# A new order of work inside latent attention, and a one-column silu in delta attention

## The edit

On TensorE, ScalarE and VectorE the steps of an iteration are put into another order, and so are those of the drain; the steps themselves stay. The memset of lpad stands ahead of the loop and no longer behind it. In delta attention ScalarE does a silu of one column of a constant into a new buffer, after the second exponential of a head and ahead of its fourth first tap.

```diff
+        early = sb("early", [P, 1])
...
                         exp(a, 0)
                         exp(a, 1)
+                        act.activation(early[:], env.c("ident")[:, 0:1], ACT.Silu)
                         tap0(a, 3)
... TensorE, the loop
                     queries(i, 0, 1)
+                    if j >= 0:
+                        scores(j, 1)
+                        turn(j, 0, 0)
                     if j >= 1:
                         outputs(j - 1, 3)
-                    if j >= 0:
-                        scores(j, 1)
                     queries(i, 0, 2)
                     if j >= 0:
-                        turn(j, 0, 0)
+                        turn(j, 0, 1)
                     queries(i, 1, 0)
                     if j >= 0:
-                        turn(j, 0, 1)
                         scores(j, 2)
                     queries(i, 1, 1)
+                    queries(i, 1, 2)
                     if j >= 0:
-                        attend(j, 0)
                         turn(j, 1, 0)
                     latent_queries(i, 0)
                     if j >= 0:
+                        scores(j, 3)
+                        attend(j, 0)
                         turn(j, 1, 1)
-                    queries(i, 1, 2)
-                    if j >= 0:
-                        attend(j, 1)
-                        scores(j, 3)
-                        turn(j, 2, 0)
                     latent_queries(i, 1)
                     if j >= 0:
+                        turn(j, 2, 0)
+                        attend(j, 1)
                         turn(j, 2, 1)
                         outputs(j, 0)
-                        attend(j, 2)
-                        outputs(j, 1)
-                    if i + 1 < PAIRS:
+                    if i < LAST:
                         absorb(i + 1)
                     if j >= 0:
+                        outputs(j, 1)
                         turn(j, 3, 0)
-                    if i + 1 < PAIRS:
+                        attend(j, 2)
+                        turn(j, 3, 1)
+                    if i < LAST:
                         output_weights(i + 1)
                     if j >= 0:
-                        turn(j, 3, 1)
                         attend(j, 3)
... ScalarE, the loop
                         exp(j, 0)
+                        copy_eT(j, 0, 0)
                         exp(j, 1)
-                        copy_eT(j, 0, 0)
                         copy_eT(j, 0, 1)
...
                         copy_eT(j, 2, 1)
-                    if i + 1 < PAIRS:
-                        copy_absorbed(i + 1)
-                    if j >= 0:
                         copy_eT(j, 3, 0)
                         copy_eT(j, 3, 1)
+                    if i < LAST:
+                        copy_absorbed(i + 1)
... VectorE, the loop
                     rope(i, 0, 0)
                     if j >= 1:
                         add(j - 1, 2)
+                    if j >= 0:
+                        norm(j, 0)
+                        maximum(j, 1)
                     rope(i, 0, 1)
                     if j >= 1:
                         add(j - 1, 3)
+                    rope(i, 0, 2)
                     if j >= 0:
-                        norm(j, 0)
-                        maximum(j, 1)
-                    rope(i, 0, 2)
+                        norm(j, 1)
                     rope(i, 1, 0)
                     if j >= 0:
-                        norm(j, 1)
                         maximum(j, 2)
                     rope(i, 1, 1)
                     rope(i, 1, 2)
                     if j >= 0:
+                        maximum(j, 3)
                         norm(j, 2)
-                        maximum(j, 3)
... TensorE, the drain
+                scores(LAST, 0)
+                scores(LAST, 1)
                 outputs(LAST - 1, 2)
-                scores(LAST, 0)
-                outputs(LAST - 1, 3)
-                scores(LAST, 1)
+                scores(LAST, 2)
                 turn(LAST, 0, 0)
                 turn(LAST, 0, 1)
-                scores(LAST, 2)
+                scores(LAST, 3)
                 attend(LAST, 0)
                 turn(LAST, 1, 0)
                 turn(LAST, 1, 1)
-                scores(LAST, 3)
+                outputs(LAST - 1, 3)
                 attend(LAST, 1)
                 turn(LAST, 2, 0)
+                outputs(LAST, 0)
                 turn(LAST, 2, 1)
-                outputs(LAST, 0)
+                turn(LAST, 3, 0)
+                outputs(LAST, 1)
                 attend(LAST, 2)
-                outputs(LAST, 1)
-                turn(LAST, 3, 0)
                 turn(LAST, 3, 1)
```

More of the change, by code:

```diff
@@ L2812, in _ @@
                 exp(LAST, 3)
-                for b in (2, 3):
-                    copy_eT(LAST, b, 0)
-                    copy_eT(LAST, b, 1)
+                copy_eT(LAST, 2, 0)
+                copy_eT(LAST, 2, 1)
+                copy_eT(LAST, 3, 0)
+                copy_eT(LAST, 3, 1)
                 def copy_y(n, m):
@@ L2935, in chain @@
                     dve.wait_ge(step, count[0])
+                chain(dve.memset(lpad[:], NEG))
                 dve.wait_ge(sim_summed, 1)
@@ L3106, in normalise_out @@
                     dve.tensor_scalar(env.x[:, t, :], env.x[:, t, :], o_mv[:, t, 0:1], o_rstd[:, t:t + 1], ALU.subtract, ALU.mult).then_inc(o_normed, 1)
-                chain(dve.memset(lpad[:], NEG))
                 maximum(LAST, 0)
-                add(LAST - 1, 2)
                 maximum(LAST, 1)
-                add(LAST - 1, 3)
                 norm(LAST, 0)
@@ L3115, in _ @@
                 norm(LAST, 1)
+                add(LAST - 1, 2)
                 maximum(LAST, 3)
+                norm(LAST, 2)
+                add(LAST - 1, 3)
                 copy_cx(LAST, 0)
-                norm(LAST, 2)
+                norm(LAST, 3)
                 add(LAST, 0)
@@ L3121, in _ @@
                 x_stats(1)
-                norm(LAST, 3)
                 add(LAST, 1)
```

## The computation

```python
# latent attention: 16 heads, latent width 64
q_hk = (hidden_q @ Wq.T).reshape(Bv, Sv, H, K)
q_big = jnp.einsum('bshk,hkq->bshq', q_hk, w_kc_q)
q_big = _apply_rope(q_big, sin_q, cos_q)
kv_r = _apply_rope(kv_c, sin_k[None], cos_k[None])
q_r = jnp.einsum('bshq,hqr->bhsr', q_big, W_qr)
k_r = jnp.einsum('bld,hdr->bhlr', kv_r, W_kr)
scores = jnp.einsum('bhsr,bhlr->bhsl', q_r, k_r)
attn = jax.nn.softmax(scores, axis=-1)
ctx_c = jnp.einsum('bhsl,bld->bhsd', attn, kv_r)
ctx_lat = jnp.einsum('bhsd,hkd->bhsk', ctx_c, w_kc_kv)
return ctx_lat.transpose(0, 2, 1, 3).reshape(Bv, Sv, H * K) @ Wo.T

# delta attention, the part with the silu
q, k, v = (silu(short_conv(hidden_states @ W)) for W in (Wq, Wk, Wv))
```

## The kernel as it stood

| What | Before |
| --- | --- |
| time, median of 3 | 1564.4 us (1560.39 to 1571.42) |
| profiled execution: its time, its span | 1560.39 us, 1558.6 us |
| busy: PE, DVE, ACT, POOL | 1295.6, 833.0, 540.4, 515.3 us |
| mean granted TensorE clock | 0.899 |
| PE queries (L2433), x192 | 93.8 us, first 942.0, last 1258.0 us |
| ACT exp (L2771), x128 | 59.0 us |
| DVE norm (L2917), x128 | 53.4 us |

### Profiler output for the unedited kernel

How to read it: one execution, slowest core, us unless ns; L and a number is a source line. 1 busy time by engine, 2 the same in 40 slices (tenths; PEclk the granted TensorE clock), 3 DMA queues, 4 the chain that set the end, 5 groups by cost and what they waited for, 6 DMA issues and landing times. The chain is left out here.

```text
span 1558.6 us, 24915 instructions
## 1 busy us (share of the span) xinstructions
PE 1295.6 (83%) x9098; PEld 843.0 (54%) x9098; DVE 833.0 (53%) x1815; ACT 540.4 (35%) x1236; POOL 515.3 (33%) x596
## 2 busy tenths in 40 slices
PE   7999998343936788999999938888888877999998
PEld 4876966222523446667677824444444434444477
DVE  5365363562376667676653263565656546363433
ACT  4474562210223766566652211333232333100000
POOL 4363452406342675575571012111111111140000
PEclk9999998656876899999996767999999999999999
DMA  4000002924862011222112011000002000654100
GB/s 134 19 20 13 20 13 88 294 74 98 221 220 69 15 26 35 35 36 32 30 24 32 2 31 42 21 9 25 24 24 85 0 1 6 190 165 125 51 4 24
DMA packets 169048, 92.68 MB, mean 59 GB/s; under 512 B 91441, under 2 KB 161945, under 8 KB 168817
## 3 DMA queue, kind: packets, MB, share of 16 engines
q1 hardware_dynamic: 160784, 74.42, 18.5%
q0 software_dynamic: 4496, 13.33, 3.0%
q10 hardware_dynamic: 3664, 3.55, 0.7%
HBM read 76.82 MB, written 15.79 MB: 59 GB/s over the span
## 5 line engine op out<-in xcount | busy, mean ns | idle before, releaser
L2638 PE MATMUL la_banks<-la_xe,la_f_w 128*128 128x512 f32 x348 | 153.1, 598 | 3.5 <-DVE la_xe L3040 3.5
L3204 POOL TENSOR_TENSOR la_area<-la_area 128x512 f32<-128x512 f32 x48 | 60.5, 1274 | 262.7 <-DVE la_area L2897 200.0
L1956 DVE SCALAR_TENSOR_TENSOR dh_front<-dh_pj,df_conv,dh_front 128x510 f32<-128x510 f32 x144 | 107.4, 746 | 71.7 <-ACT dh_front L1696 68.1
L2638 PEld LDWEIGHTS la_banks<-la_xe,la_f_w 128*128 128x128 f32 x348 | 66.0, 192 | 84.7 <-issue 84.6
L2771 ACT ACTIVATE la_area<-la_banks,la_nmax 128x256 f32<-128x256 f32 x128 | 59.0, 473 | 145.7 <-DVE la_nmax L2906 145.7
L2433 PE MATMUL la_banks<-xT,la_area 128*128 128x512 f32 x192 | 93.8, 616 | 0.6 <-ACT la_area L2755 0.6
L337 POOL TENSOR_TENSOR wa_qkT<-wa_t_cos,wa_t_sin 128x512 f32<-128x512 f32 x40 | 50.8, 1271 | 98.7 <-DVE wa_t_sin L312 98.7
L3040 DVE TENSOR_TENSOR la_xe<-xT,la_area 128x1024 f32<-128x1024 f32 x29 | 52.5, 1828 | 56.5 <-PE la_banks L2638 49.8
L2475 PE MATMUL la_banks<-const,la_area 128*128 128x128 f32 x256 | 41.9, 291 | 46.6 <-DVE la_area L2917 31.1
L341 POOL TENSOR_TENSOR wa_masked<-wa_probs,const 128x384 f32<-128x384 f32 x64 | 63.7, 1000 | 29.9 <-ACT wa_probs L358 29.9
L2475 PEld LDWEIGHTS la_banks<-const,la_area 128*128 128x128 f32 x256 | 29.3, 146 | 77.1 <-DVE la_area L2917 41.8
(11 more groups left out here) (565 smaller groups left out, 3039.0 us busy)
## 6 DMA issues: line engine op xcount, KB each, us to landing
placed<-mw_rows SPq DMA_DIRECT2D x8, 768.0 KB, 8.2
mw_gu<-in_L_ffn_w_gate SPq DMA_DIRECT2D x16, 384.0 KB
mw_gu<-in_L_ffn_w_up SPq DMA_DIRECT2D x16, 384.0 KB
mw_d<-in_L_ffn_w_down SPq DMA_DIRECT2D x16, 384.0 KB, 8.6
mw_rows<-placed SPq DMA_DIRECT2D x8, 768.0 KB, 5.3
la_area<-w_table POOLq DMA_DIRECT2D x6, 1024.0 KB, 12.8
la_f_w<-in_L_ffn_q_proj SPq DMA_DIRECT2D x32, 128.0 KB, 2.2
la_f_w<-in_L_ffn_k_proj SPq DMA_DIRECT2D x32, 128.0 KB, 2.4
```

What stands on the lines that cost most here:

```text
L1956: dve.scalar_tensor_tensor(dst, src[:, :, 0:SEQ - j], conv[:, a, m, D_CONV - 1 - j:D_CONV - j], dst, ALU.mult, ALU.add).then_inc(tapped, 1)
L2638: mm = pe.matmul(acc[c][m], f_w[n % SLOTS][:, m, k, :], xe[(n - U) % RING][:, k, :], start=first and k == 0, stop=last and k == KC - 1)
L3204: pool.tensor_tensor(qrot[:, c, n, :], prod[:, c, 2 * n, :], prod[:, c, 2 * n + 1, :], ALU.add).then_inc(rotated, 1)
```

## Expected

The prediction took TensorE to bound the latent stage, with waits and a halved clock to remove. It took 45 us for seven pairs and 2 us for the drain: 1564 - 45 - 2 = 1517 us, range 1497 to 1541.

## On the chip

The edit saved 6.0% of the run time.

The changed kernel takes 1468.37 us (median of 4 runs, 1467.93 to 1470.04); the kernel before, timed with it, takes 1562.39 us (1556.05 to 1571.42). The ratio is 0.9396, 95% interval 0.9348 to 0.9445: 94 us less. The profiled execution took 1467.93 us, its span is 1466.2 us, 92.4 us less than before. TensorE's mean granted clock is 0.911 (0.899 before).

What follows compares the result with a forecast made beforehand.

Steps and rivals of the forecast that it cites:

- TensorE bounds the loop, and its waits and its half clock are what can go: Latent stage: every other engine serves TensorE; a 45.0 us pair holds 6.2 us of waits and some 2.5 us of halved clock.
- Of 8.7 us I count on 6.5: Latent loop: of 8.7 us a pair of waits and half clock, 6.5 us would go, 45 us over seven pairs.
- walking the new order product by product with the old durations: Latent loop: following the new order by old durations found TensorE nearly gapless, about 38 us a pair.
- The new drain at 2 us: Work on the last pair behind the latent loop: its new order was to give 2 us.
- The one-column silu counted as nothing: Delta attention: it moves a 1283 ns table load from the last silu to ahead of a tap; counted at nothing.
- The wait of VectorE for taps: Delta attention: VectorE often waits for the tap that the table load is moved ahead of, 68.1 us in all.
- The strongest way to the other side, 1580 us: Loop finds as many new waits as it loses; load delays the tap in twelve heads, 15 us, giving 1580 us.

## Looking back

### Why the prediction was right in its direction and wrong in its size

The prediction was 1517 us, range 1497 to 1541, faster with a chance of 0.90. It came out at 1468 us: faster, but 29 us below the range.

**The main cause of the outcome** is that in latent attention TensorE, the bounding engine, no longer waits. A pair of heads took 44.5 us, with TensorE idle for 6.5 us and some of its work at a lower clock; it now takes 35.5 us, idle for 0.3, at a granted clock of 1.00 instead of 0.95. Seven iterations give 62 of 92 us. The largest single step is the third query product of a pair's second half, which now stands ahead of the first latent queries (the products that follow the rotated queries). Behind them, VectorE rotated it ahead of a normalisation for which a turn (a group of transposes) waited 2.38 us, and the second latent queries then ran 4.44 us instead of 2.74. Moved alone in the old kernel it gave 27 us (1536.8). Put behind the first latent queries in the new order, directly ahead of the second ones, it cost 52 us (1520.8): these waited 3.53 us for its rotation and addition and then ran 4.54 us. That is not its old place, so 52 us is what this place costs and not what the step gave. The steps add up by pair, in this order: 44.5 us before, 41.1 with that product alone, 39.9 with TensorE's list (but for one output), 36.4 with VectorE's list and that output, 35.5 with ScalarE's.

- **TensorE bounds the loop, and its waits and its half clock are what can go: right.** The prediction found 6.2 us of waits and 2.5 us of clock a pair, 8.7 together; 8.9 us went. That the totals are so close is in part luck. The clock's part was read too high: scores at 1.84 us, 0.8 of the 2.5, stood in one pair of seven, and by the busy time at a full clock with most waits still there (35.9 us against 38.0) it was some 2.1. The 0.7 us that TensorE's work shrank besides was not in the sum.
- **"Of 8.7 us I count on 6.5": wrong, and it cost 17 us.** This is the term of the sum that was most mis-sized: 45 us for the loop, and 62 came. It rested on walking the new order product by product with the old durations, which gave 38 us a pair. Such a walk counts too much, as the rows of successive products overlap: those of one pair of the changed kernel add up to 39.1 us, while the pair takes 35.5 (a query product is 1.88 us as a row and 1.72 us on the chain). A better bound stood in the profile before: 38.0 us busy a pair, less what the half clock added, is 35.5 by the prediction's own 2.5 us and 35.9 by the 2.1 us above; 35.2 us busy were measured.
- **The first iteration, not counted: 5 us.** It makes queries without scores, and there the second latent queries wait for rotation and addition. The time from the load of the context to the first scores fell from 47.2 to 42.4 us, and with the third query product behind the first latent queries it was 43.5; five other kernels that have it early took 38.8 to 41.7, so the size of this term is known to a few microseconds only.
- **The new drain at 2 us: wrong, it was 10.** The drain is the work on the last pair behind the loop, and the prediction gave no row for its 2 us. TensorE was idle for 12.2 of its 33.2 us, at a clock of 0.90; after, for 4.2 of 23.0. With the old order of the drain alone put back the kernel took 1481.6 us, 13 more, and its drain 33.2 us.
- **The one-column silu counted as nothing: wrong, it was some 13 of the 15 us ahead of latent attention.** Without it the kernel took 1486.6 us. The load of 1.28 us stood straight ahead of the last silu of each head, with TensorE waiting for that silu; in its new place, behind the exponentials and ahead of the head's fourth tap (a first step of its short convolution), it fills 1.12 us in which ScalarE waited for TensorE anyway, and that tap starts only 0.3 us later behind the exponential. A head became 26.5 - 25.3 = 1.2 us shorter (from one exponential's table load to the next). The wait of VectorE for taps, on which the prediction went, told nothing of it: it is 71.9 us now against 68.1. Three rows decided: how long ScalarE was idle ahead of the load in its old place (0.1 us in all), how long ahead of the fourth tap, and who waited behind the silu (TensorE's transposes, 8.1 us over six heads; now 0.6).
- **The strongest way to the other side, 1580 us, did not come.** It had the load delay the fourth tap in each head by its whole length; that tap had 1.12 us to spare. And the new order makes almost no waits of its own: 0.2 us a pair.

Together the loop, the first iteration, the drain and the silu make up 17 + 5 + 8 + 15 = 45 of the 49 us by which the prediction was off; 2 more lie in the kernel before, which took 1562 us beside the changed one and not 1564.

The Trainium skill, page "ScalarE: Activation LUTs", section "What ACT_TABLE_LOAD costs", puts a switch of table sets at about 1283 ns for the load and some 1380 ns for a drain. The load agrees with this trace (1283 ns); the drain does not show here: the load starts at 665.00 us and the silu at 666.29, so a switch costs 1.3 us in this kernel, and the measured 1.2 us a head goes with that.

The Trainium skill, page "TensorE: Matmul & The Clock Gate", Part 1, says that an idle TensorE drops from 2.4 to 1.2 GHz. The traces agree in kind: the latent queries behind waits of 2.38 and 3.53 us took 4.44 and 4.54 us against 2.74 in the gapless loop, where the granted clock is 1.00. Not every such wait did it, as the last section shows.

### What to carry to other kernels

Where one engine bounds a pipelined loop, its own busy time per iteration at a full clock is nearly the floor, and the new order here reached it (35.5 us a pair, 35.2 busy): take the floor from the profile (busy time less what the half clock added), not from adding up single durations, and ask of each product whether something else stands between it and the last link of the chain that it feeds. A step's price depends on what stands around it: one product moved early gave 27 us in the old order, and put late in the new one, directly ahead of its consumer, it cost 52 us, so an order is judged whole.

A table load can be placed by hand, with a one-column activation, into a stretch where ScalarE waits anyway; look at the idle time of the instruction after the place and at who waits behind the old place.

A prologue and a drain have rows of their own. Here they gave 15 of the 77 us that came from the latent stage, and the prediction counted them at 2.

### What the runs showed of the hardware

A wait of the same length, in the same place, did not always bring the half clock. With TensorE's new order but VectorE's and ScalarE's old ones, the first turn of a pair waited 2.74 us for VectorE in each of five pairs. In two of them the query products behind it took 1.88 us, full speed, at a granted clock of 1.00 for the pair; in three they took 2.85 to 3.22 us, at 0.96. One pair of each kind, in the timeline of that kernel (TensorE, 995 to 1195 us):

```profile
1045.41 1.12 PE L2477 MATMUL la_banks<-const,la_area 128*128 128x128 f32 x4 [2.74 <-DVE la_area L2918]
1046.32 3.08 PE L2435 MATMUL la_banks<-xT,la_area 128*128 128x512 f32 x4
...
1125.51 0.66 PE L2477 MATMUL la_banks<-const,la_area 128*128 128x128 f32 x4 [2.74 <-DVE la_area L2918]
1126.00 1.88 PE L2435 MATMUL la_banks<-xT,la_area 128*128 128x512 f32 x4
```

In the kernel before, a wait of 2.38 us ahead of a turn was followed by slow latent queries in all seven pairs (3.87 to 4.44 us instead of 2.74). So the length of the wait alone does not tell which; what else decides was not tried.

VectorE's four normalisations of a batch take 1.14 us together, or 2.03 to 2.58. Both kinds stand close together in the kernel after, in VectorE's timeline:

```profile
1102.12 2.04 DVE L2916 TENSOR_SCALAR la_area<-la_area,la_rec 128x256 f32<-128x256 f32 x4
...
1112.07 1.14 DVE L2916 TENSOR_SCALAR la_area<-la_area,la_rec 128x256 f32<-128x256 f32 x4
```

The longer ones start while GpSimd adds rotated queries: an addition ran from 1101.95 to 1103.22 us, and the first of the four normalisations took 1.25 us and ended at 1103.37. Over four pairs of the kernel before and five of the kernel after, all 13 long batches start during such an addition and none of the 23 short ones does. That the normalisation is held up by the addition is suggested by this, and was not isolated.
